# Order of the query halves in causal attention units, stored copies of the pieces, and where the first sums are turned into shares

### Which function is being tuned?

```
x = x + attn_a(layernorm(x))      # causal, softmax(q k' / 4), 16 heads of 16, x is [2, 2048, 256]
x = x + ffn(layernorm(x))         # shared expert + top 2 of 8 experts
x = x + attn_b(layernorm(x))      # all keys; 3 more score columns: q_stp . cross(k3, v3)
x = x + ffn(layernorm(x))
```

### What does the change do?

1. Causal units take the first 1024 queries first (5 steps), then the last 1024 (13 steps). The maxima of the half taken first are turned one step after they are complete instead of two.
2. The six pieces in the order that the q and k tiles want are stored to DRAM (three transfers for each stored block, some with a repeated source), and a unit loads each tile with one transfer over 96 rows (and one of 18 in the second attention) instead of three (six).
3. The row of maxima for the next unit is issued ahead of the outputs of the unit's first half.
4. The sums of the first batch are fetched at unit 17 and turned into shares in unit 18, the sums of the second batch in `combine`; before, those of 31 units at the end of `units`, the last one in `combine`. The waits for outputs at the end of `units` move into `combine`.

```diff
@@ -71,8 +71,8 @@
...
         for side in "qk":
-            scratch[side] = nc.dram_tensor(f"{side}_pieces", [B, 3, D, S], BF16, kind="Internal").ap()
-            scratch[side + "x"] = nc.dram_tensor(f"{side}x_pieces", [B, 3, XR, S], BF16, kind="Internal").ap()
+            scratch[side] = nc.dram_tensor(f"{side}_pieces", [B, 6, D, S], BF16, kind="Internal").ap()
+            scratch[side + "x"] = nc.dram_tensor(f"{side}x_pieces", [B, 6, XR, S], BF16, kind="Internal").ap()
 
@@ -346,12 +346,13 @@
...
         wo_in, shares_out = sem(f"wo_in{tag}"), sem(f"shares_out{tag}")
+        o_out = [sem(f"o_out{tag}{i}") for i in range(2)]
         with ExitStack() as values_st:
...
 
-            units(nc, tag, causal, big, scratch, V, shares_out, sb, pb, sem, side_loads)
-        combine(nc, tag, big, scratch, wo_in, shares_out, sb, pb, sem)
+            units(nc, tag, causal, big, scratch, V, shares_out, o_out, sb, pb, sem, side_loads)
+        combine(nc, tag, big, scratch, wo_in, shares_out, o_out, sb, pb, sem)
 
@@ -359,6 +360,8 @@
...
     NPC = 4
+    STORED = 16 * len(Q_RUNS)
+    assert len(Q_RUNS) == len(K_RUNS)
     NPQ = 5 if extra else 4
@@ -389,7 +392,7 @@
...
 
-            eng.wait_ge(stored[k % NPC], 16 * (i * (2 * NI // NPC) + k // NPC + 1))
+            eng.wait_ge(stored[k % NPC], STORED * (i * (2 * NI // NPC) + k // NPC + 1))
 
@@ -595,27 +598,31 @@
...
             for n in range(NPC):
-                sp.sem_inc(stored[n], 16)
+                sp.sem_inc(stored[n], STORED)
             for i, par, g, more in groups(sp):
...
                     sp.wait_ge(s["p2_ready"], 2 * i * NI + k + 1 + 1)
-                    if n < 4:
-                        dst = scratch["q" if n < 2 else "k"][bass.ds(b, 1), :, (n % 2) * P:(n % 2 + 1) * P, bass.ds(t0, G)]
-                        rows = P
-                    else:
-                        dst = scratch["qx" if n == 4 else "kx"][bass.ds(b, 1), :, :, bass.ds(t0, G)]
-                        rows = XR
-                    sp.dma_start(dst.rearrange("b k r t -> r (b k) t"), PC[k % NPC][0:rows, :, :]).then_inc(stored[k % NPC], 16)
+                    side = "q" if n < 2 or n == 4 else "k"
+                    into, first_row, rows = (side, (n % 2) * P, P) if n < 4 else (side + "x", 0, XR)
+                    place = 0
+                    for first, pieces, copies in (Q_RUNS if side == "q" else K_RUNS):
+                        dst = scratch[into][bass.ds(b, 1), place:place + pieces * copies, first_row:first_row + rows,
+                                            bass.ds(t0, G)]
+                        src = PC[k % NPC][0:rows, first:first + pieces, :]
+                        if copies > 1:
+                            src = PC[k % NPC][0:rows, first, :].unsqueeze(1).to_broadcast([rows, copies, G])
+                        sp.dma_start(dst.rearrange("b k r t -> r (b k) t"), src).then_inc(stored[k % NPC], 16)
+                        place += pieces * copies
             for n in range(NPC):
-                sp.wait_ge(stored[n], 16 * NI * NG // NPC + 16)
+                sp.wait_ge(stored[n], STORED * (NI * NG // NPC + 1))
 
...
     HALF = S // 2
-    order = [1, 0]
+    order = [0, 1] if causal else [1, 0]
 
@@ -658,7 +665,7 @@
...
 
-def units(nc, tag, causal, big, scratch, V, shares_out, sb, pb, sem, side_loads):
+def units(nc, tag, causal, big, scratch, V, shares_out, o_out, sb, pb, sem, side_loads):
 
@@ -672,6 +679,7 @@
...
     OUT = 16 * 5
+    FIRST_SUMS = U // B + 1
     assert NS % 2 == 0
@@ -692,7 +700,7 @@
...
     MAX_FIRST = next(x for x in range(shift, NS) if at[x] and at[x][-1] >= first_half - 1)
-    TURN_SECOND, TURN_FIRST = MAX_SECOND + 2, MAX_FIRST + 2
+    TURN_SECOND, TURN_FIRST = MAX_SECOND + 2, MAX_FIRST + (1 if causal else 2)
     assert TURN_FIRST < NS and TURN_SECOND < H1
@@ -724,6 +732,7 @@
...
         PR = [sb(f"PR{tag}{i}", [P, HALF], F32, st) for i in range(NP)]
+        sums = sb(f"sums_first{tag}", [P, D], F32, st)
         Osb = [sb(f"Osb{tag}{i}", [P, D], F32, st) for i in range(2)]
@@ -740,8 +749,7 @@
...
         nm_rows = [sem(f"nm_rows{tag}{i}") for i in range(2)]
-        o_out = [sem(f"o_out{tag}{i}") for i in range(2)]
-        nload = 6 + (6 if extra else 0)
+        nload = 4 if extra else 2
         block = st.enter_context(nc.Block())
@@ -806,18 +814,12 @@
...
 
-            for side, buf, runs in (("q", QS, Q_RUNS), ("k", KS, K_RUNS)):
-                if side not in sides:
-                    continue
-                for scr, width, row in [(scratch[side], HD, 0)] + ([(scratch[side + "x"], C3, PIECE_ROWS)] if extra else []):
-                    for first, pieces, copies in runs:
-                        n = pieces * copies * width
-                        src = scr[bass.ds(b, 1), first:first + pieces, bass.ds(h * width, width), :]\
-                            .rearrange("b k r t -> (b k) r t")
-                        if copies > 1:
-                            src = src.to_broadcast([copies, width, S])
-                        sp.dma_start(buf[um][row:row + n, :], src).then_inc(loaded[um], 16)
-                        row += n
+            for side, buf in (("q", QS), ("k", KS)):
+                if side in sides:
+                    sp.dma_start(buf[um][0:PIECE_ROWS, :], scratch[side][b, :, h * HD:(h + 1) * HD, :]).then_inc(loaded[um], 16)
+                    if extra:
+                        sp.dma_start(buf[um][PIECE_ROWS:NK, :], scratch[side + "x"][b, :, h * C3:(h + 1) * C3, :])\
+                            .then_inc(loaded[um], 16)
 
@@ -858,23 +860,20 @@
...
                     side_loads(sp, u)
-                put_output(u, 0)
                 if u + 1 < U:
                     put_max(u + 1, (um + 1) % SETS, u, 0)
-
-
-            sums = QS[(U - 3) % SETS][:, :].bitcast(F32)
-            sp.wait_ge(s["scores_ready"], (U - 2) * NS)
-            for pos in range(2):
-                sp.wait_ge(o_out[pos], OUT * (U - 1))
-            sp.dma_start(sums[0:4 * (U - 1), 0:G], sums_of(heads, 0, U - 1)).then_inc(s["sums_in"], 16)
-            sp.wait_ge(s["shares_made"], 1)
-            sp.dma_start(shares[0:U - 1, :].rearrange("u (a t) -> u a t", t=G), sums[0:4 * (U - 1), 0:G])\
-                .then_inc(shares_out, 16)
+                put_output(u, 0)
+                if u == FIRST_SUMS:
+
+                    for pos in range(2):
+                        sp.wait_ge(o_out[pos], OUT * (U // B))
+                    sp.dma_start(sums[:, :], sums_of(heads, 0)).then_inc(s["sums_in"], 16)
+                if u == FIRST_SUMS + 1:
+                    sp.wait_ge(s["shares_made"], 1)
+                    sp.dma_start(sums_of(shares, 0), sums[:, :]).then_inc(shares_out, 16)
+
+
             put_output(U - 1, 1)
-            for pos in range(2):
-                sp.wait_ge(o_out[pos], OUT * U)
-            sp.wait_ge(shares_out, 16)
 
@@ -1079,19 +1078,21 @@
...
                         take_turn(u + 1, 0, u, pm)
+                    if u == FIRST_SUMS + 1 and x == 4:
+                        dve.wait_ge(s["sums_in"], 16)
+                        nc.vector.reciprocal(sums[:, :], sums[:, :]).then_inc(s["shares_made"], 1)
 
             unit_loop(dve, emit)
-            sums = QS[(U - 3) % SETS][:, :].bitcast(F32)
-            dve.wait_ge(s["sums_in"], 16)
-            nc.vector.reciprocal(sums[0:4 * (U - 1), 0:G], sums[0:4 * (U - 1), 0:G]).then_inc(s["shares_made"], 1)
-
-
-def sums_of(heads, u, n):
-
-    return heads[u:u + n, HD, :].rearrange("u (a t) -> u a t", t=G)
-
-
-def combine(nc, tag, big, scratch, wo_in, shares_out, sb, pb, sem):
+
+
+def sums_of(rows, b):
+
+    if len(rows.shape) == 3:
+        rows = rows[:, HD, :]
+    return rows[b * H:(b + 1) * H, :].rearrange("u (a t) -> u a t", t=D)
+
+
+def combine(nc, tag, big, scratch, wo_in, shares_out, o_out, sb, pb, sem):
 
@@ -1099,7 +1100,7 @@
...
         share = [sb(f"share{tag}{i}", [P, KD, G], F32, st) for i in range(NB)]
-        sums = sb(f"sums{tag}", [P, HD], F32, st)
+        sums = sb(f"sums{tag}", [P, D], F32, st)
         PO = [pb(f"cO{tag}{i}", [P, G], st) for i in range(4)]
@@ -1113,21 +1114,23 @@
...
                     sp.wait_ge(out_ready, 2 * (g - NB + 1))
-                if g == NG // B:
-                    sp.wait_ge(shares_out, 32)
+                if g == 0 or g == NG // B:
+                    sp.wait_ge(shares_out, 16 * (b + 1))
                 for kk in range(KD):
...
 
-            sp.dma_start(sums[:, :], heads[U - 1, HD, :].rearrange("(p c) -> p c", c=HD))\
-                .then_inc(sums_in, 16)
             for g in range(2):
                 load(g)
+            for pos in range(2):
+                sp.wait_ge(o_out[pos], 16 * 5 * U)
+            sp.dma_start(sums[:, :], sums_of(heads, 1)).then_inc(sums_in, 16)
+            load(2)
             sp.wait_ge(shares_made, 1)
-            sp.dma_start(shares[U - 1, :].rearrange("(p c) -> p c", c=HD), sums[:, :]).then_inc(shares_out, 16)
-            for g in range(2, NG):
```

(7 more changed lines are left out.)

### Where does the old version spend its time?

The page is one execution under the profiler, slowest core; times in us unless marked ns, Lnnn a source line. Parts: engine busy times, 40 slices in busy tenths (PEclk is TensorE's granted clock), DMA queues, the critical chain, the costliest instruction groups (busy, mean ns, idle before and its releaser), DMA issues. The chain is left out here.

```text
span 3794.4 us, 115524 instructions
## 1 busy us (share of the span) xinstructions
PE 3411.1 (90%) x47280; PEld 2481.3 (65%) x47281; DVE 2653.2 (70%) x5432; ACT 2091.5 (55%) x2845; POOL 402.4 (11%) x708
## 2 busy tenths in 40 slices
PE   5799999999847899979799999999999997589998
PEld 3367666676534566534388888888888884456664
DVE  4688888888643222366799999999999994612224
ACT  2466666666611233237377777777777775113331
POOL 0000000000015000420000000000000000250006
PEclk7899999999978999989799999999999998899999
DMA  4321212212122221233111001100110001121114
GB/s 145 111 77 57 67 58 70 63 56 73 45 94 75 65 63 61 79 94 106 35 32 35 29 28 34 34 29 28 35 32 30 28 29 39 73 92 63 61 59 136
DMA packets 190613, 229.79 MB, mean 61 GB/s; under 512 B 34907, under 2 KB 156516, under 8 KB 190164
## 3 DMA queue, kind: packets, MB, share of 16 engines
q1 hardware_dynamic: 169742, 188.23, 15.6%
q0 software_dynamic: 12288, 33.57, 2.7%
q10 hardware_dynamic: 8134, 1.43, 0.2%
HBM read 126.41 MB, written 96.21 MB: 59 GB/s over the span
## 5 line engine op out<-in xcount | busy, mean ns | idle before, releaser
L1041 DVE TENSOR_REDUCE mxB<-MB 128x1 f32<-128x512 f32 x2048 | 1327.5, 689 | 16.2 <-PE MB L886 15.4
L1005 ACT ACTIVATE PRB<-SB 128x1024 f32<-128x1024 f32 x1024 | 1047.2, 1026 | 313.6 <-PE SB L886 312.2
L886 PE MATMUL MB<-KSB,QSB 114*32 114x512 bf16 x8192 | 974.7, 387 | 26.9 <-DMA KSB<-kx_pieces 26.4
L1005 ACT ACTIVATE PRA<-SA 128x1024 f32<-128x1024 f32 (+1 forms) x576 | 562.6, 979 | 296.8 <-PE SA L886 294.4
L886 PE MATMUL SB<-QSB,KSB 116*32 116x512 bf16 x8192 | 713.6, 380 | 0.0
L945 PE MATMUL OB<-PRB,VhB 128*32 128x256 f32 x8192 | 708.9, 380 | 0.9 <-ACT OsbB L997 0.7
L1041 DVE TENSOR_REDUCE mxA<-MA 128x1 f32<-128x512 f32 x768 | 505.5, 687 | 121.4 <-PE MA L886 109.4
L886 PE MATMUL MA<-KSA,QSA 96*32 96x512 bf16 (+3 forms) x5120 | 480.2, 362 | 30.4 <-DMA KSA<-k_pieces 21.8
L886 PEld LDWEIGHTS MB<-KSB,QSB 114*32 114x32 bf16 x8192 | 371.6, 95 | 131.7 <-DVE mxB L1041 37.6
L945 PEld LDWEIGHTS OB<-PRB,VhB 128*32 128x32 f32 x8192 | 402.0, 111 | 65.9 <-issue 13.5
L886 PE MATMUL SA<-QSA,KSA 98*32 98x512 bf16 (+3 forms) x5120 | 382.0, 356 | 52.2 <-DMA QSA<-nmTA 52.2
(11 more groups left out here) (296 smaller groups left out, 3793.6 us busy)
## 6 DMA issues: line engine op xcount, KB each, us to landing
slots_in<-zeros SPq DMA_DIRECT2D x9, 1024.0 KB, 9.0
XN_allA<-slots_in SPq DMA_DIRECT2D x72, 128.0 KB, 2.0
slots_out<-XN_allA SPq DMA_DIRECT2D x72, 128.0 KB, 1.7
XN_allB<-slots_in SPq DMA_DIRECT2D x72, 128.0 KB, 2.0
slots_out<-XN_allB SPq DMA_DIRECT2D x72, 128.0 KB, 1.7
q_pieces<-PCA SPq DMA_DIRECT2D x16, 384.0 KB, 2.5
k_pieces<-PCA SPq DMA_DIRECT2D x16, 384.0 KB, 2.5
QSA<-q_pieces SPq DMA_DIRECT2D x32, 192.0 KB
```

The source lines that it names most:

```text
L886: last = nc.tensor.matmul(out[32 * j:32 * j + 32, :], weights[:, 32 * j:32 * j + 32], moving, start=start, stop=stop)
L1005: nc.scalar.activation(PR[(u * NS + x) % NP][:, lo:], SP_[x % 2][:, lo:], ACT.Exp)\
L1041: last = nc.vector.tensor_reduce(out, scores_in, AX.X, ALU.max)
```

### How fast was the old version?

| | us |
|---|---|
| time, median of 3 (lowest, highest) | 3787.0 (3785.56, 3787.44) |
| profiled execution, time and its span | 3796.23, 3794.4 |
| causal units: first scores to last output copy | 195.06 to 1035.73 (26.3 each) |
| second attention: first chunk of maxima | 1829.93 |
| second attention: last output copy, first load of `combine` | 3195.53, 3207.67 |

### What was predicted before the run?

TensorE was taken to pace the causal units and VectorE the second attention's. Units 0, seams -22, reciprocal +2, first loads -14 and stores +8 summed to about -26, so 3761 us, range 3730 to 3790.

### What happened to the run time?

New time over old: 1.0088, so slower.

The changed kernel takes 3824.4 us (median of 5 runs, 3812.7 to 3832.1) against 3787.4 us before on the same chip: ratio 1.0088, 95% interval 1.0062 to 1.0115. By this ratio it is slower by about 33 us (the medians are 37 apart), where 26 us faster was forecast.

What follows compares the result with a forecast made beforehand.

Steps and rivals of the forecast that it cites:

- The wait at the start of a unit would go: Causal units: TensorE's wait for the row of maxima, 1.65 us at each boundary, about 51 us over 31, disappears.
- A wait of 1.4 us would come back at step 5: Causal units: the second half's row, needed at step 5 instead of 13, lands late, costing 1.4 us per unit.
- The issue time: Causal units: the second half's row is issued 6.1 us after the unit's start, behind the previous unit's five outputs.
- no change give or take 25: Causal units in all: 1.4 us of wait returns for 1.65 removed, counted as 0, give or take 25 us.
- the landing time: Causal units: the second half's row, issued at 6.1 us into the unit, would land at about 8.0.
- The risk that was named: Row at step 5 lands 1 us later in 31 units, behind loads; stores stretch both projections by 12 us: 3806 us.
- the reciprocal: Inside the second attention's VectorE-bound units: the added reciprocal costs 2 us.
- The seams: After the units' last output copy, moving the first sums to unit 17 gains 16 us (causal) and 6 (second attention).
- The first loads: TensorE's wait for first loads shrinks with a third of the transfers: -6 us causal, -8 in the second attention.
- The doubled stores: Both projections: twice the bytes stored, three transfers for one, queues filling to near 280 GB/s, +4 us each.

### Why was the prediction wrong?

**The main cause.** The causal units became 56 us slower (840.7 to 896.7 us), because the row of maxima of the second half, now needed at step 5 of a unit, is issued while the loads of a later unit still occupy the DMA engines that it needs. From its issue to its first use it took 3.65 us in the changed kernel (median), 1.91 before, and 1.94 in a unit of the changed kernel that issues no load. With the loads issued behind the row, the kernel took 3758 us instead of 3824; with the loads left in place but reading 96 consecutive rows, which spreads them over all 16 engines (and computes on the wrong heads' data, with the same work), 3757; with the old order of halves, the old two steps before the turn and all else as changed, 3709. The new order in the kernel before, with nothing else, took 4043. So the loads are what turns the order into a loss against the kernel before; but even with them out of the way the new order stays some 48 us behind the old one, where TensorE waits 1.7 us for rows in all, instead of 38 to 40.

**The wait at the start of a unit would go: right.** All 32 waits for the row in the changed kernel, one in each unit, are at step 5; none is left at a unit's start. But the order was not needed for it: with the old order, and the row issued ahead of the five outputs, that wait went too (1.7 us in all units).

**A wait of 1.4 us would come back at step 5: this step failed.** It took the time from issue to landing, 1.9 us, from the old boundary between units, and there the row was issued 0.7 us ahead of the loads; the row of the second half was already issued behind them in the trace before, but nobody waited for it, so its landing could not be read off a wait. The measured wait is 88.5 us in 32 times, 2.8 each, for 52.2 before. The issue time was about right (6.5 us after the first load; 6.1 after the unit's start was assumed), and so was the rest of the working: with the loads out of the way, by either edit, the wait was 1.2 to 1.3 us in each unit and the causal units took 828 and 831 us, inside the forecast of no change give or take 25. The term that failed is the landing time, 1.9 us assumed and 3.65 measured. Why the landing took longer, the runs show step by step. The DMA share during the loads is 0.35 to 0.42 at 143 to 161 GB/s; issuing them on another queue did not help (3.62 us), a source of 96 consecutive rows instead of six stretches of 16 did (1.93 us, share 0.92 to 0.98). The Trainium skill, "DMA: Bandwidth & Descriptors", section "Why a DMA increments its semaphore by 16 and not by 1", says that a transfer from SyncE or ScalarE is split over the largest number of engines, up to 16, that divides the slowest dimension of both its sides, and on the lowest-numbered ones. By that rule 6 x 16 rows into 96 take 6, 96 into 96 take 16, and the row of maxima (16 partitions into 2) takes 2, which lie among the loads' six. The traces agree for the loads (0.37 is 6 of 16; about all with one block); which engines the row used, no view here shows. The section "Queues, rings and completion order" says that the signal of completion is ordered behind every earlier write of that engine, across its queues. That agrees with the loads on ScalarE's queue, which left the row at 3.62 us.

**The clock: not in the sum.** Of the 56 us, 41 are idle time of TensorE (59.6 us to 100.6) and 15 are more busy time for the same matmuls. After a wait of 2.78 us the granted clock stood at 0.50; over the units it fell from 0.97 to 0.96 of full speed. The other traces bear out that a longer wait costs busy time too. The same matmuls of the causal units kept TensorE busy for 766 us at a clock of 1.00 where it waited 1.7 us for rows, 774 to 776 at 0.99 with 38 to 40 us of wait, 781 at 0.97 with 52, and 829 at 0.87 with 254. With 86 to 89 us of wait it was 786, 790 and 796 at 0.98, 0.97 and 0.96, so some 10 us of this differ between executions. The prediction had no term for it.

**The risk that was named came nearest.** The strongest way to the other side was a row at step 5 that lands later, behind the loads, by 1 us in each unit, together with stores that stretch each projection by 12 us: 3806 us. (That sum leaves out the 2 us that the forecast itself puts on the reciprocal; with it, it is 3808.) The mechanism is the one that came; its size was 1.7 us a unit, and 56 us in the units instead of 31. Slower than before had a chance of 0.11, though the trace before held a warning: in its DMA rates the loads of such a unit, issued from 617.16 on, cannot have been done when the second half's row was issued at 624.45. From 617 to 625 us all transfers together moved about 590 KB (the sum of the GB/s of eight rows like these, an estimate), and the loads alone are 786:

```profile
621.00:622.00 1.00, 0.87 (x16) 0.22 (x8) 1.00 (x3) 1.00 (x3) 0.92 (x3) 1.00 0.56 119
622.00:623.00 1.00, 0.90 (x20) 0.62 (x24) 1.00 (x5) 0.58 (x1) 0.07 (x1) 1.00 0.27 58
...
624.00:625.00 1.00, 1.00 (x24) 0.75 (x20) 0.79 (x4) 0.82 (x2) 0.00 (x0) 1.00 0.41 122
```

(the columns are those of PE, PEld, DVE, ACT and POOL, then the granted clock, the DMA share and GB/s).

**The seams (from the last output copy of the units to the first scaling in `combine`): right in kind, and low in size.** Forecast were gains of 16 and 6 us; measured 19.8 and 9.4. The old seam of the causal units waited for one transfer of 248 KB that took 12 us from its issue, at a steady 25 GB/s and a DMA share of 0.06, which is one engine of 16. Moved into unit 17 with 128 partitions, it costs nothing that shows. The 2 us put on the reciprocal in the second attention's units measured 0.7. In the two traces the scaling and output projection of the second attention took 5.7 us longer (44.6 to 50.3), a term that the prediction did not have. The change is not shown to be the cause: five other kernels with the new `combine` took 45.7 to 47.8 us there, and the kernel before with only the order swapped, which has the old one, took 47.2. All terms but the units were forecast at -26 us and measured at -20.

**The first loads: half of what was forecast.** From the end of a projection to the first chunk of maxima, 3.5 and 4.3 us went instead of 6 and 8. The single transfers run on about six engines, so fewer issues did not make the bytes much faster. In the kernel whose causal loads read 96 consecutive rows, TensorE's idle time ahead of the first chunk was 13.3 us, against 18.2 in the changed kernel and 21.8 before.

**The doubled stores: about right in sum.** Forecast were 4 us in each projection; the first grew by 1.4 and the second by 9.3. There ScalarE waited 18.9 us for blocks to be stored, before 6.8. Over the first projection (60 to 154 us) the DMA engines moved 249 GB/s at a share of 0.74, before 131 at 0.39; the prediction had near 280.

### What carries over to other kernels?

Before a wait is moved, look at what else is in flight at its new place: read the landing time of a small transfer there, not at its old place, and if nobody waits for it there, take the DMA share around it and assume the worst until it is measured. A large transfer that shows a DMA share well below 1 while it runs (0.37 here) is on few engines and holds up small transfers that share them, on either of the two queues tried here; give both sides a slowest dimension that 16 divides (96 rows into 96 here). Issue a small transfer that an engine will wait for ahead of bulk that nobody waits for: with the old order and the row ahead of the outputs, 52 us of wait became 1.7. When a change has several parts, time them apart: here all parts but one gained 2.2% together, and the one made a loss of it.

### What did the runs show of the hardware?

- A row of 4 KB took 8.15 us (median) from issue to use in the kernel before with the order swapped; in the unit shown, the DMA share was 0.07 to 0.14 in the last 6 us of the wait. With no loads in its way it took 1.9 us.
- Moving the transfers ahead of it to the other queue left it as late (3.65 and 3.62 us); changing their shape did not (1.93).
- The row's use came 8.8 to 9.6 us after the issue of the second load in 25 of 29 units, whether the row was issued 5.6 or 7.1 us after that load.
- The same two loads of 384 KB ran at 143 to 161 GB/s as six stretches of 16 rows and at 291 to 311 GB/s as 96 rows.
- A transfer of 248 KB into 124 partitions, read as 31 units of four rows each, moved at 25 GB/s, a DMA share of 0.06.
- After TensorE had been idle for 2.78 us in this kernel, the granted clock stood at 0.50 (1.2 GHz); after 0.90 us it was still 1.00.
